# Own gather on TensorE: three chunks for two groups of edges instead of four chunks for three groups

**Trace summary.** How to read it: one execution, slowest core, us unless ns; L and a number is a source line. 1 busy time by engine, 2 the same in 40 slices (tenths; PEclk the granted TensorE clock), 3 DMA queues, 4 the chain that set the end, 5 groups by cost and what they waited for, 6 DMA issues and landing times.

```text
span 2291.6 us, 55182 instructions
## 1 busy us (share of the span) xinstructions
PE 2023.4 (88%) x15614; PEld 1738.6 (76%) x15614; DVE 1655.0 (72%) x4033; ACT 1525.5 (67%) x2564; POOL 1618.1 (71%) x1702
## 2 busy tenths in 40 slices
PE   2799999999999998898999899899989769999995
PEld 2577777777777776777777777777777669999995
DVE  2877777777777774587777777777777477778776
ACT  1688878778787875377787878778788443333333
POOL 2577777777777777377777777777777467777772
PEclk8899999999999999899999999999999889999998
DMA  5343343334333334334333433433333222222221
GB/s 137 91 104 105 104 105 101 103 104 105 104 104 102 102 103 121 102 94 106 101 104 103 105 105 105 105 100 103 104 105 105 56 72 54 54 53 54 53 52 47
DMA packets 153926, 214.17 MB, mean 93 GB/s; under 512 B 72835, under 2 KB 106489, under 8 KB 153710
## 3 DMA queue, kind: packets, MB, share of 16 engines
q0 software_dynamic: 54032, 110.68, 19.4%
q1 hardware_dynamic: 92638, 98.41, 15.3%
q10 hardware_dynamic: 7168, 4.09, 0.8%
HBM read 202.89 MB, written 10.12 MB: 93 GB/s over the span
## 4 chain that ended last, share of the span: by engine, by line
POOL 35%; PE 24%; issue 24%; DVE 7%; ACT 4%; DMA 3%; DVEq 1%; POOLq 0%; SPq 0%; ACTq 0%
POOL gat L567 33%; PE ps L715 9%; PE ps L797 5%; PE ps L788 4%; DVE shot L1377 2%; POOL msg L567 2%; PE ps L629 2%; PE ps L636 2%; DMA gat<-p_dram,idx 1%; ACT away L998 1%; DMA gat<-dst_row 1%; PE ps L642 1%; DVE msg L1397 1%; ACT msg L1028 1%; PE ps L696 1%
## 5 line engine op out<-in xcount | busy, mean ns | idle before, releaser
L567 POOL DMA_INDIRECT gat<-p_dram,idx x1352 | 1290.1, 954 | 452.5 <-issue 407.8
L1377 DVE TENSOR_SCALAR shot<-ps,row_id 128x512 fp32r<-128x512 f16 x1254 | 850.4, 742 | 208.7 <-PE ps L715 125.1
L715 PE MATMUL ps<-shot,p_hi 128*128 128x512 f32 x1650 | 683.7, 414 | 2.3 <-issue 1.3
L715 PE MATMUL ps<-shot,p_lo 128*128 128x512 f32 x1650 | 662.7, 402 | 0.0
L629 PEld LDWEIGHTS ps<-rhs,lhs 96*128 96x128 f32 x3232 | 407.8, 194 | 35.0 <-ACT lhs L974 18.6
L629 PE MATMUL ps<-rhs,lhs 96*128 96x128 f32 x3232 | 416.8, 279 | 17.5 <-ACT lhs L974 17.5
L715 PEld LDWEIGHTS ps<-shot,p_hi 128*128 128x128 f32 x1650 | 322.3, 195 | 94.8 <-issue 30.2
L715 PEld LDWEIGHTS ps<-shot,p_lo 128*128 128x128 f32 x1650 | 322.2, 195 | 63.2
L998 ACT ACTIVATE away<-ids_row,row_neg 128x512 f32<-128x512 f16 x396 | 284.1, 717 | 20.7 <-PE ps L715 2.5
L636 PE MATMUL ps<-msg,hot 128*32 128x128 f32 (+1 forms) x3552 | 178.2, 287 | 132.8 <-ACT msg L1028 90.9
L1397 DVE TENSOR_TENSOR msg<-ps,gat 128x512 f32<-128x512 f32 (+2 forms) x404 | 228.5, 595 | 75.2 <-DMA gat<-p_dram,idx 38.7
(11 more groups left out here) (169 smaller groups left out, 2232.6 us busy)
## 6 DMA issues: line engine op xcount, KB each, us to landing
dbc<-dst_row SPq DMA_DIRECT2D x202, 256.0 KB
lhs<-eaT SPq DMA_DIRECT2D x202, 128.0 KB
gat<-p_dram,idx POOLq DMA_INDIRECT x1352
rhs<-q_dram SPq DMA_DIRECT2D x202, 32.0 KB
idx<-src_g SPq DMA_DIRECT2D x202, 4.0 KB
p_dram<-node_a ACTq DMA_DIRECT2D x12, 256.0 KB
q_dram<-node_b SPq DMA_DIRECT2D x12, 256.0 KB, 3.3
gat<-z_dram,zidx POOLq DMA_INDIRECT x168
```

Source lines behind the costliest of these rows:

```text
L567: return pool.indirect_dma_start(out=out_, out_offset=None, in_=table, in_offset=bass.IndirectOffsetOnAxis(ap=index, axis=0))
L715: mm = nc.tensor.matmul(ps_own, table[:, t, :], shot_tile(k, t), start=(t == 0 and table is p_hi), stop=(t == HI - 1 and table is p_lo))
L1377: last = V.tensor_scalar(shot_tile(k, t), ps_ids, row_id[:, t:t + 1], None, ALU.is_equal)
```

**Timings so far.**

| | before |
|---|---|
| time, median of 3 | 2295.6 us (2291.99 to 2297.32) |
| profiled execution: its time, its span | 2293.65 us, 2291.6 us |
| busy: TensorE, VectorE, ScalarE, GpSimd | 88%, 72%, 67%, 71% |
| chain that ended last: GpSimd, "issue", TensorE, VectorE | 35%, 24%, 24%, 7% |
| indirect DMAs from `p_dram` | 1352 |
| granted TensorE clock, mean | 0.959 |

**Task.**

```python
for _ in range(2):                        # passes 0 and 1 of the kernel
    h_i, h_j = h[src], h[dst]
    m = relu(concat([h_i, h_j, edge_attr]) @ We1 + be1) @ We2 + be2
    h = h + segment_sum(m, dst)
x = layernorm(x + h + bias)
x = layernorm(x + relu(gcn(x)) + x)       # pass 2 of the kernel
```

**Modification.** A batch of own work now serves two groups with three chunks: the one-hot tiles are 384 columns wide instead of 512, and each step does three of the six parts instead of two. `shot` still holds three parts. Of the 25 tiles of a batch ScalarE makes four (parts 1, 2, 4 and 5) instead of six, VectorE 21 instead of 19. The groups are unrolled by two instead of six.

```diff
 MID = HI * P // 2
-CYCLE = 6
+CYCLE = 2
+OWN_COLS = 3 * P
+STEP_PARTS = 3
 Z_SLOTS = 4
 OWN_FROM = 2
-BATCHES = (NG - OWN_FROM) // 3
+BATCHES = (NG - 1 - OWN_FROM) // 2
 OWN_LAST = NG - 1
...
 LOWER = -4096
-BY_ACT = 1
+BY_ACT = [0, 1, 1] * 2
 KEYS = HI * CW
...
         ident16 = sb("ident16", [P, P], f16)
-        own_rows = sb("own_rows", [P, 4, P])
+        own_rows = sb("own_rows", [P, 3, P])
         row_id = sb("row_id", [P, HI])
         row_neg = sb("row_neg", [P, HI])
-        away = sb("away", [P, 4 * P])
-        ids_row = sb("ids_row", [P, 4 * P], f16)
+        away = sb("away", [P, OWN_COLS])
+        ids_row = sb("ids_row", [P, OWN_COLS], f16)
 
...
 
-        ps_own = ps[:, 6, :]
-        ps_ids = ps[:, 7, :].bitcast(f16)[:, 0:4 * P]
+        ps_own = ps[:, 6, 0:OWN_COLS]
+        ps_ids = ps[:, 7, :].bitcast(f16)[:, 0:OWN_COLS]
 
         def shot_tile(k, t):
-            return shot[:, RING[k % 3] + t - PARTS6[k][0], :]
+            return shot[:, RING[k % 3] + t - PARTS6[k][0], 0:OWN_COLS]
 
...
                 return []
-            return [CH - 2, CH - 1] if (r - OWN_FROM) % 3 == 2 else [CH - 1]
+            return [CH - 2, CH - 1] if (r - OWN_FROM) % 2 == 1 else [CH - 1]
 
...
         TAILS = [late_rows(NG - 1), late_rows(NG - 2)]
-        PER_CYCLE = late_rows(3 * CYCLE) - late_rows(2 * CYCLE)
+        PER_CYCLE = [late_rows(3 * CYCLE + s) - late_rows(2 * CYCLE + s) for s in range(2)]
 
...
                 return 16 * (p * TAILS[s] + late_rows(CYCLE * i + r))
-            return i * (16 * PER_CYCLE) + 16 * (p * TAILS[s] + late_rows(2 * CYCLE + r) - 2 * PER_CYCLE)
+            return i * (16 * PER_CYCLE[s]) + 16 * (p * TAILS[s] + late_rows(2 * CYCLE + r) - 2 * PER_CYCLE[s])
 
...
                 step(0, g)
-            with eng.Fori(1, (NG - 1) // CYCLE) as i:
+            with eng.Fori(1, BATCHES - 1) as i:
                 for r in range(CYCLE):
                     step(i, r)
-            for g in range((NG - 1) // CYCLE * CYCLE, NG):
+            for g in range((BATCHES - 1) * CYCLE, NG):
                 step(g // CYCLE, g % CYCLE)
...
         def making(i, r):
-            q = i * 2 + (r + 1) // 3
+            q = i
             return None if type(i) is int and q >= BATCHES else q
...
             return p * BATCHES + q
+
+        def act_tiles(p, q, k):
+            return batch(p, q) * sum(BY_ACT) + sum(BY_ACT[:k])
 
...
                     def turn_ids(q):
-                        for n in range(4):
-                            col = own_ids[:, n // 3, bass.ds(q * 3 + OWN_FROM + n - n // 3, 1)].to_broadcast([P, P])
+                        for n in range(3):
+                            col = own_ids[:, n // 2, bass.ds(q * 2 + OWN_FROM + n - n // 2, 1)].to_broadcast([P, P])
                             tr = nc.tensor.transpose(ps_ids[:, n * P:(n + 1) * P], col, ident16[:, :])
...
                         pe.wait_ge(shot_made, done + 1)
-                        pe.wait_ge(ahot_made, done + 1)
-                        if k == 4 and not (type(q) is int and q == BATCHES - 1):
-                            pe.wait_ge(shot_made, done + 2)
+                        pe.wait_ge(ahot_made, act_tiles(p, q, k) + BY_ACT[k])
+                        if k == 3 and not (type(q) is int and q == BATCHES - 1):
+                            pe.wait_ge(shot_made, done + 3)
                             turn_ids(q + 1)
...
                             for table in (p_hi, p_lo):
-                                nc.tensor.matmul(ps_own, table[:, t, :], shot[:, t, :], start=True, stop=True)
+                                nc.tensor.matmul(ps_own, table[:, t, :], shot[:, t, 0:OWN_COLS], start=True, stop=True)
 
...
                         own = own_chunks(g, r)
-                        u = (r - OWN_FROM) % 3
-                        q = i * 2 + (r - OWN_FROM) // 3
+                        u = (r - OWN_FROM) % 2
+                        q = i - 1
                         pe.wait_ge(oht_made, n + 1)
...
                                 pe.wait_ge(own_copied, batch(p, q) + 1)
-                            last = pre_products(s, h, [(c, u if c == CH - 1 else 3) for c in own] if h else ())
+                            last = pre_products(s, h, [(c, u if c == CH - 1 else 2) for c in own] if h else ())
                             last.then_inc(pre_mm, 1)
...
                         q = making(i, r)
-                        k = (r + 1) % 3 * 2
+                        k = r % 2 * STEP_PARTS
                         if q is not None:
-                            own_part(k, q)
-                            own_part(k + 1, q)
+                            for part in range(k, k + STEP_PARTS):
+                                own_part(part, q)
                         if type(g) is not int or g < NG - 1:
...
                         products(0, 0)
-                        own_part(0, 0)
-                        own_part(1, 0)
                         groups(pe, step)
...
                         def own_tile(k, q):
-                            done = batch(p, q) * 6 + k
+                            if not BY_ACT[k]:
+                                return
+                            done = act_tiles(p, q, k)
                             if not (p == 0 and type(q) is int and q == 0 and k < 3):
-                                act.wait_ge(own_mm, done - 2)
+                                act.wait_ge(own_mm, batch(p, q) * 6 + k - 2)
                             if not (type(done) is int and done == 0):
...
                             q = making(i, r)
-                            if r % 3 == 1 and q is not None and not (type(q) is int and q == BATCHES - 1):
+                            if r % 2 == 1 and q is not None and not (type(q) is int and q == BATCHES - 1):
                                 keep_ids(q + 1)
...
                             q = making(i, r)
-                            if (r + 1) % 3 == 2 and q is not None:
+                            if r % 2 == 1 and q is not None:
                                 act.wait_ge(own_mm, batch(p, q) * 6 + 6)
...
                                 q = making(*ahead(i, r))
-                                k = (r + 2) % 3 * 2
+                                k = (r + 1) % 2 * STEP_PARTS
                                 if q is not None:
-                                    own_tile(k, q)
-                                    own_tile(k + 1, q)
+                                    for part in range(k, k + STEP_PARTS):
+                                        own_tile(part, q)
                             n = nth(p, g)
...
                         act.wait_ge(part_less, p + 1)
-                        for k in range(4):
+                        for k in range(STEP_PARTS):
                             own_tile(k, 0)
...
                         dve.wait_ge(q_out, 16 * len(QUADS) * (p + 1))
-                        for k in range(4):
+                        for k in range(STEP_PARTS):
                             own_hots(k, 0)
...
                         t0, n = PARTS6[k]
-                        for t in range(t0, t0 + n - BY_ACT):
+                        for t in range(t0, t0 + n - BY_ACT[k]):
                             last = V.tensor_scalar(shot_tile(k, t), ps_ids, row_id[:, t:t + 1], None, ALU.is_equal)
...
                         q = making(*ahead(i, r))
-                        k = (r + 2) % 3 * 2
+                        k = (r + 1) % 2 * STEP_PARTS
                         if q is not None:
-                            own_hots(k, q)
-                            own_hots(k + 1, q)
+                            for part in range(k, k + STEP_PARTS):
+                                own_hots(part, q)
                         if again(p, g):
```

**Forecast.** The prediction took a loop through the three-part ring as bound: adds 1.24, relu to sums 1.0, first own part 1.6, one-hots 5.7, waits 0.2, 9.7 us; 1.37 us more for some 200 groups, 275 us, gave 2570 us, range 2460 to 2650.

**Effect.** The kernel now needs 15.4% more time.

| | before | changed |
|---|---|---|
| time, median | 2294.2 us (4 runs, 2292.0 to 2297.3) | 2648.3 us (4 runs, 2646.2 to 2650.5) |
| span of the profiled execution | 2291.6 us | 2646.6 us |
| busy: TensorE, VectorE, ScalarE, GpSimd | 88%, 72%, 67%, 71% | 83%, 71%, 56%, 61% |
| indirect DMAs from `p_dram` | 1352 | 1318 |
| granted TensorE clock, mean | 0.959 | 0.94 |

The kernel is slower by 354 us: ratio 1.154, 95% interval 1.153 to 1.156. Every engine has a lower busy share than before, which is what a loop of waits looks like.

A forecast was written before the change was run, and what follows sets the result against it.

The forecast's parts named there:

- the loop: Through the ring of three parts, the next step's first one-hot waits for this step's first own part: 9.7 us instead of 8.33.
- GpSimd would stop being the bound: In the gathering passes, GpSimd, which bounds the kernel before at 8.33 us for a group, was expected not to stay the bound.
- the saved gathers: About 16 gathers fewer in each pass, 32 in all, at 1.25 us each: 40 us if GpSimd stays the bound.
- A one-hot tile of 384 columns: On VectorE, 0.545 us estimated against 0.67 us for 512 columns; one-hots 5.7 us for a group instead of 4.2.
- TensorE's own matmuls: On TensorE, about 0.17 us apart at 384 columns instead of 0.23; 4.3 us for a group instead of 3.8, which alone fits.
- from the end of the adds to the first own matmul: In the turn for one group: 1.0 us from relu start to sums end, plus 0.2 us for waits between engines.
- adds 1.24 us forecast: VectorE's two adds in the turn for one group: 0.68 + 0.56 = 1.24 us.
- one-hots up to the next adds: VectorE's one-hots in the turn for one group: 10.5 tiles instead of 6.33, 5.7 us.
- the first own part: On TensorE, eight matmuls with the pipeline's end, 1.6 us in the turn for one group.
- The strongest rival forecast: One-hots overlap better, VectorE keeps up with the gathers and the saved gathers show: 2255 us; faster had chance 0.08.

**Why the prediction was right about the loop and short by 78 us.**

The main cause of the slowdown is a wait that the change adds, not the work it adds. The ring `shot` holds three parts of one-hot tiles and each step now makes three, so VectorE's one-hots for the next step wait for TensorE's first own part of this step (its products with the tiles of that part), which waits for the sums, the relu and VectorE's adds of the group before. With room for six parts, and the same tiles and columns, the kernel took 2352 us instead of 2648: 296 of the 354 us. The kernel before, with nothing changed but the same wait of VectorE put in, went from 2294 to 2538 us (one run). Part of what the wait costs comes through TensorE's clock, as told below.

Step by step:

- GpSimd would stop being the bound, and the saved gathers (some 32 forecast, 34 in the traces, 1.25 us each, about 42 us) would not show. Right. They didn't show even with the wait taken away (2352 us), since TensorE's own program, with a stretch of ScalarE in it, then took 8.67 us for a group, and 6.5 gathers need 8.13.
- A one-hot tile of 384 columns would cost VectorE 0.545 us. Right: 11 tiles took 5.87 us, 0.53 each. Against the 0.67 us of 512 columns, 128 columns cost 0.14 us; by these two widths about 0.1 us of a tile doesn't shrink with it, an estimate. VectorE's columns grow by 24% for a group (10.5 x 384 against 6.33 x 512), its one-hot time by a third (10.5 x 0.53 = 5.6 us against 6.33 x 0.67 = 4.2), because of that part. The Trainium skill's page "VectorE: DVE Perf Modes" states under "Why PSUM operands drop a tier" that an operand in PSUM keeps fp32 work at one element in a cycle, and under "Specifications" that the engine runs at 0.96 GHz, so 128 elements would take 0.13 us, an estimate. These tiles read the ids from PSUM and write 32-bit values, and the trace's 0.14 us for 128 columns agrees.
- TensorE's own matmuls would follow each other every 0.17 us. Right: 0.175 us (404.63 to 404.81 and on), while the clock is full. The Trainium skill's page "TensorE: Matmul & The Clock Gate", under "Wait — 56ns, not 53.3ns?", has N / 2.4 GHz plus about 2.5 ns from one matmul to the next, an estimate of 163 ns for 384 columns. The trace has about 12 ns more, and the measurement stands. For half clock the same section of the Trainium skill has N / 1.2 GHz, an estimate of 320 ns. The trace agrees, with 0.32 us (721.70 to 722.02 below).
- The loop would take 9.7 us for a group. Right in kind, too short in size: it took 10.24 us on average in pass 0. Two things are in the difference, and the trace of the changed kernel from 401 to 790 us, 38 turns, parts them. The turns at full clock took 10.14 and 9.66 us alternately, 9.90 on average, so the sum itself was short by under 0.2 us. Within it one term was too small: from the end of the adds to the first own matmul it allowed 1.2 us (1.0 from the start of the relu to the end of the sums, 0.2 for waits), and it was 1.66 and 1.57 us in the turns from 401.54 and 411.69. The relu here is three instructions in line (512 columns, the own chunks from PSUM, the rest), and the last eight of the sums' matmuls follow only its last one; in the turn of the kernel before that was read for this term, the relu of the 512 columns was done before the second add ended, and the forecast counted from the start of the last of the three. The other terms took most of that back: adds 1.24 us forecast, 1.01 and 1.15 measured; one-hots up to the next adds 5.7, measured 5.79 and 5.26; only the first own part was longer too, 1.6 against 1.69.
- The clock was not in the sum at all, and it is the larger part of the miss. In 10 of the 38 turns TensorE, having waited for the relu, comes back at half clock, and then the first own part takes longer in the very place where VectorE waits for it: these turns took 10.9 us on average where the same kind at full clock took 9.66. Spread over all turns that is 0.3 us, some 65 us over the 196 turns of both passes, an estimate. With the 0.16 us a turn of the point before it comes to some 96 us, more than the 78 that were missed; the forecast had counted 200 turns, and where the rest of that difference goes isn't shown. Three stretches of 2 us of the changed kernel show one of them; the granted clock is the third number from the end:

```profile
719.00:721.00 2.00, 1.03 (x17) 0.37 (x18) 1.44 (x7) 1.21 (x3) 1.11 (x1) 0.87 0.24 68
721.00:723.00 2.00, 2.00 (x12) 1.99 (x10) 0.00 (x0) 1.57 (x3) 1.39 (x3) 0.50 0.18 49
723.00:725.00 2.00, 2.00 (x11) 2.00 (x10) 0.88 (x2) 1.49 (x2) 1.63 (x2) 0.78 0.28 66
```

TensorE had been idle for half of the first stretch; in the second it works all the time at 0.50, 1.2 GHz, and VectorE does nothing. What VectorE does next, from the timeline:

```profile
721.70 0.52 PE L720 MATMUL ps<-shot,p_lo 128*128 128x384 f32 x1
...
722.02 0.52 PE L720 MATMUL ps<-shot,p_hi 128*128 128x384 f32 x1
...
724.12 5.34 DVE L1382 TENSOR_SCALAR shot<-ps,row_id 128x384 fp32r<-128x384 f16 x10 [3.69 <-PE ps L720]
...
729.38 1.01 DVE L1402 TENSOR_TENSOR msg<-ps,gat 128x512 f32<-128x512 f32 x2
```

The turn from 718.43 (the adds before) to 729.38 took 10.95 us, its first own part 2.9 us instead of 1.7.

- The strongest rival forecast was 2255 us, if the one-hots overlapped well enough for the saved gathers to show. It did not come about, and no run here reached it.

How far the loop's parts are shown: leaving one VectorE tile out of each step took 84 us off, so the one-hots are in it; four slots in the same bytes, which free only the first part of a step, took 75 us off. In both a part of the gain is clock: at full clock the turns of pass 0 took 9.57 and 9.45 us instead of 9.90. So is a part of the 296 us that the room for six parts gave: at full clock the turns of pass 0 took 8.66 us with it and 9.90 without, which over the 196 turns is some 243 us, an estimate, and the rest is clock. That the remaining 58 us, between the kernel with room for six parts and the kernel before, are TensorE's and ScalarE's order of work is read from the chain of that kernel and from what adding to it did: moving one more tile of each step to ScalarE made it 208 us slower. No run took this order apart, and the unrolling by two is in the 58 us as well, so how they divide stays open.

**What to carry to other kernels.**

When a change makes more of a buffered thing in each step, count the slots against the parts made in a step: with slots equal to parts, the producer waits for the consumer in the same step, and the two engines' times add up instead of overlapping. Write down the whole turn (who waits for whose first instruction, through which helpers) and compare it with the bound; the busy share of an engine (VectorE's was 72% before and 71% after) doesn't show it. A tile moved to an engine with idle time goes into that engine's program order: see what it is put ahead of.

**What the runs showed of the hardware that was not expected.**

A short wait of TensorE, repeated in every step, can take its clock down and make a loop longer than the sum of its parts. With one wait added to the kernel before, TensorE was granted 0.98 from 400 to 800 us and 0.89 from 1300 to 1700 us (0.99 and 0.97 without it), and a group took 9.26 and 10.06 us. With room for six parts the clock was 1.00 in both stretches. The length of the wait alone doesn't decide it: from 400 to 800 us the changed kernel's TensorE was idle for 1.50 us before the sums in each of the 19 steps that begin a batch, and came back at half clock after 10 of them and at full clock after 9. What does decide it isn't shown here. Between full and half clock the distance of 384-column matmuls was 0.175 and 0.32 us.
